# Attention scores on four quarters of the matmul array, with two PSUM banks for each unit

### What does this kernel compute?

```python
# 16 heads of 64, chunks of CS = 64 tokens
attn = einsum('bhcqd,bhckd->bhcqk', q, k) * SCALE      # inside each chunk
attn = where(mask, -65000.0, attn)                     # causal
attn = softmax(attn)
out_local = einsum('bhcqk,bhckd->bhcqd', attn, v)
cross = sigmoid(einsum('bhcsd,bhcd->bhcs', q, cum_k) * SCALE)
out = out_local + cross[..., None] * cum_v * 0.5       # cum_*: sums of earlier chunks' means
```

### What was edited?

A unit's scores now fill the first half of each bank of `PVt` (even units) or `SS` (odd units), one bank for each head. Four of the 64x64 matmuls follow each other on the four corners of the array: the head sets the rows, the parity of the chunk pair the columns. The mask seeds, maximum, subtraction and exponential read the new layout with the same number of elements; the operand of `pv` follows it. Because the gates share `PVt` with unit 6, their matmuls now wait for that unit's exponential instead of an earlier block's eviction; they stand behind v piece 7 instead of before it, and ScalarE does the exponential of unit 7 and the eviction of v piece 7 before the four gate functions instead of between them.

```diff
+        def unit_ps(f):
+            return (PVt, SS)[f % 2][:].rearrange("p (h w) -> p h w", h=2)[:, :, 0:256]
+        def unit_rows(f):
+            return unit_ps(f).rearrange("p h (s k) -> p h s k", k=64)
...
-                for c in range(8):
-                    for hp in range(2):
-                        rows = slice(hp * 64, hp * 64 + 64)
-                        mm = te.matmul(SS[rows, so + c * 64:so + c * 64 + 64],
-                                       qT[rows, f, c * 64:c * 64 + 64],
-                                       kT[rows, f % 2, c * 64:c * 64 + 64],
-                                       start=False, stop=True, skip_group_check=True)
+                for s in range(4):
+                    for g in range(2):
+                        c = s // 2 * 4 + g * 2 + s % 2
+                        for hp in range(2):
+                            rows = slice(hp * 64, hp * 64 + 64)
+                            mm = te.matmul(unit_rows(f)[g * 64:g * 64 + 64, hp, s],
+                                           qT[rows, f, c * 64:c * 64 + 64],
+                                           kT[rows, f % 2, c * 64:c * 64 + 64],
+                                           start=False, stop=True, skip_group_check=True)
...
             def gates(b):
                 te.wait_ge(s_glh, 4 * b + 4)
-                if b > 0:
-                    te.wait_ge(s_aev, 4 * b - 1)
+                te.wait_ge(s_exp, 8 * b + 7)
...
-                                    PT[par * 64:par * 64 + 64, f, i4, hp * 64:hp * 64 + 64],
+                                    PT[par * 64:par * 64 + 64, f, hp * 2 + i4 // 2,
+                                       i4 % 2 * 64:i4 % 2 * 64 + 64],
...
                 v_piece(b, 6)
+                v_piece(b, 7)
                 gates(b)
-                v_piece(b, 7)
...
                 evict_v(6)
+                exp_unit(7)
+                evict_v(7)
                 sc.wait_ge(s_gate, b + 1)
                 a_step.up(sc.activation(gate, gate, AF.Relu, bias=gcl[:, 0:1]))
                 sc.wait_ge(a_step.sem, a_step.n)
                 a_step.up(sc.activation(gate, gate, AF.Exp, scale=-GS, bias=gcl[:, 1:2]))
-                exp_unit(7)
-                evict_v(7)
...
-                    d_step.up(v.tensor_reduce(smx[:].unsqueeze(2), s3, axis=AX.X, op=MAX))
+                    d_step.up(v.tensor_reduce(by_row(smx[:]).unsqueeze(3), s4, axis=AX.X, op=MAX))
```

More of the change, by code:

```diff
@@ L264, in expand, with by_row @@
                 m.unsqueeze(1).unsqueeze(3).broadcast_to((128, 4, 8, 16)), MULT)
+        def unit_ps(f):
+            return (PVt, SS)[f % 2][:].rearrange("p (h w) -> p h w", h=2)[:, :, 0:256]
+        def unit_rows(f):
+            return unit_ps(f).rearrange("p h (s k) -> p h s k", k=64)
+        def by_row(t):
+            return t.rearrange("p (h s) -> p h s", h=2)
         def bank(d):
@@ L404, in scores @@
                 te.wait_ge(s_ev, EMPTIED["k", b, f][1])
-                so = f % 2 * 512
                 if u < 2:
-                    te.matmul(SS[:, so:so + 512].rearrange("p (c k) -> p c k", k=64), idn[:],
-                              maskneg.unsqueeze(1).broadcast_to((128, 8, 64)),
-                              start=True, stop=False, skip_group_check=True)
+                    for hp in range(2):
+                        te.matmul(unit_rows(f)[:, hp], idn[:],
+                                  maskneg.unsqueeze(1).broadcast_to((128, 4, 64)),
+                                  start=True, stop=False, skip_group_check=True)
                 else:
                     te.wait_ge(s_seed, u - 1)
-                for c in range(8):
-                    for hp in range(2):
-                        rows = slice(hp * 64, hp * 64 + 64)
-                        mm = te.matmul(SS[rows, so + c * 64:so + c * 64 + 64],
-                                       qT[rows, f, c * 64:c * 64 + 64],
-                                       kT[rows, f % 2, c * 64:c * 64 + 64],
-                                       start=False, stop=True, skip_group_check=True)
+                for s in range(4):
+                    for g in range(2):
+                        c = s // 2 * 4 + g * 2 + s % 2
+                        for hp in range(2):
+                            rows = slice(hp * 64, hp * 64 + 64)
[3 more added lines that the diff above has]
+                                           start=False, stop=True, skip_group_check=True)
                 mm.then_inc(s_smm, 1)
@@ L681, in exp_unit @@
                         sc.wait_ge(s_pt[(f - PBUF) % 8], 16 * (b + (f >= PBUF)))
-                    sc.activation(P[:, u % PBUF, :], SS[:, f % 2 * 512:f % 2 * 512 + 512], AF.Exp,
-                                  scale=SCALE).then_inc(s_exp, 1)
+                    sc.activation(P[:, u % PBUF, :].rearrange("p (h w) -> p h w", h=2), unit_ps(f),
+                                  AF.Exp, scale=SCALE).then_inc(s_exp, 1)
                 def seed(f):
-                    sc.copy(SS[:, f % 2 * 512:f % 2 * 512 + 512].rearrange("p (c k) -> p c k", k=64),
-                            maskneg.unsqueeze(1).broadcast_to((128, 8, 64))).then_inc(s_seed, 1)
+                    sc.copy(unit_rows(f), maskneg.unsqueeze(1).unsqueeze(1).broadcast_to(
+                        (128, 2, 4, 64))).then_inc(s_seed, 1)
                 def evict_v(f):
@@ L882, in soft_sub @@
                     u = 8 * b + f
-                    s3 = SS[:, f % 2 * 512:f % 2 * 512 + 512].rearrange("p (c k) -> p c k", k=64)
+                    s4 = unit_rows(f)
                     v.wait_ge(s_smm, u + 1)
@@ L887, in soft_sub @@
                         v.wait_ge(s_sub, u)
-                    d_step.up(v.tensor_reduce(smx[:].unsqueeze(2), s3, axis=AX.X, op=MAX))
+                    d_step.up(v.tensor_reduce(by_row(smx[:]).unsqueeze(3), s4, axis=AX.X, op=MAX))
                     v.wait_ge(d_step.sem, d_step.n)
-                    v.tensor_tensor(s3, s3, smx[:].unsqueeze(2).broadcast_to((128, 8, 64)),
+                    v.tensor_tensor(s4, s4, by_row(smx[:]).unsqueeze(3).broadcast_to((128, 2, 4, 64)),
                                     SUB).then_inc(s_sub, 1)
```

### What does the profiler show before the change?

One profiled execution on the slowest core, in us unless ns is written; L12 is line 12 of the kernel. 1 busy time (PEld: TensorE's weight loads), 2 busy tenths in 40 slices (PEclk: granted clock), 3 DMA queues, 4 the chain that ended last, 5 costly groups with the idle time before them and its releaser, 6 DMA issues.

```text
span 376.4 us, 8536 instructions; the slowest of 8 cores (372.4 to 376.4 us)
## 1 busy us (share of the span) xinstructions
PE 351.9 (94%) x2790; PEld 168.1 (45%) x2790; DVE 245.7 (65%) x435; ACT 188.1 (50%) x369; POOL 206.6 (55%) x160
## 2 busy tenths in 40 slices
PE   4697899998699899999999999999999999999994
PEld 3454644444344344444544444444444444445442
DVE  4875587487656566467758684577456554685886
ACT  2885455553360265747810256657901667544450
POOL 2897069746179168694282047755390455840292
PEclk9699999999899999999999999999999999999998
DMA  7999999999835017342766022224164122324147
GB/s 206 304 171 150 149 140 168 121 170 180 154 57 103 9 34 124 76 95 43 144 146 212 7 44 56 44 57 79 37 141 167 30 46 42 71 44 169 30 80 283
DMA packets 79227, 41.23 MB, mean 110 GB/s; under 512 B 60368, under 2 KB 74960, under 8 KB 79184
## 3 DMA queue, kind: packets, MB, share of 16 engines
q1 hardware_dynamic: 63680, 28.98, 36.2%
q0 software_dynamic: 15504, 11.70, 22.2%
HBM read 26.16 MB, written 8.39 MB: 92 GB/s over the span
## 4 chain that ended last, share of the span: by engine, by line
PE 80%; DMA 5%; issue 5%; DVE 4%; POOL 3%; ACT 1%; DVEq 0%; POOLq 0%; ACTq 0%; SPq 0%
PE D L346 18%; PE D L379 14%; PE D L387 14%; PE D L398 13%; PE D L368 11%; DMA PT<-P 4%; PE SS L416 3%; POOL stage L982 2%; PE D L502 2%; PE PVt L462 1%; PE SS L490 1%; DMA lnf<-stage 1%; DMA ln2t<-gab_in 1%; DVE x_sb L796 1%; PE SS L475 1%
## 5 line engine op out<-in xcount | busy, mean ns | idle before, releaser
L987 POOL TENSOR_TENSOR x_sb<-x_sb,bias_sb 128x1024 f32<-128x1024 f32 x32 | 75.2, 2352 | 21.4 <-ACT stage L644 17.8
L982 POOL TENSOR_SCALAR stage<-x_sb,negm,rstd 128x1024 bf16<-128x1024 f32 x42 | 50.2, 1197 | 58.6 <-ACT rstd L623 58.2
L1002 POOL TENSOR_TENSOR P<-P,smr 128x512 bf16<-128x512 bf16 x32 | 33.4, 1043 | 73.6 <-DVE smr L879 73.6
L398 PE MATMUL D<-wv,ln2t 128*128 128x512 bf16 x256 | 60.6, 379 | 0.0
L368 PE MATMUL D<-wo,qT 128*128 128x512 bf16 x256 | 57.5, 386 | 0.3
L387 PE MATMUL D<-ln2t,wqk 128*128 128x512 bf16 x240 | 57.0, 380 | 0.0
L379 PE MATMUL D<-ln2t,wqk 128*128 128x512 bf16 x240 | 56.7, 379 | 0.0
L888 DVE TENSOR_REDUCE smx<-SS 128x8 f32<-128x512 f32 x32 | 22.1, 691 | 44.1 <-PE SS L416 43.9
L702 ACT CAST qT<-D 128x512 bf16<-128x512 f32 x32 | 18.5, 578 | 57.7 <-PE D L379 53.0
L368 PEld LDWEIGHTS D<-wo,qT 128*128 128x128 bf16 x256 | 25.1, 99 | 31.2 <-issue 2.6
L709 ACT CAST kT<-D 128x512 bf16<-128x512 f32 x32 | 18.8, 586 | 39.4 <-PE D L387 38.0
(11 more groups left out here) (108 smaller groups left out, 467.5 us busy)
## 6 DMA issues: line engine op xcount, KB each, us to landing
y_out<-x_sb SPq DMA_DIRECT2D x16, 512.0 KB, 2.8
x_sb<-x_in SPq DMA_DIRECT2D x10, 512.0 KB, 9.3
wqk<-w_qk POOLq DMA_DIRECT2D x4, 1024.0 KB, 18.9
x_sb<-x_in POOLq DMA_DIRECT2D x6, 512.0 KB, 9.5
wv<-w_v POOLq DMA_DIRECT2D x2, 1024.0 KB, 21.1
wo<-w_out POOLq DMA_DIRECT2D x4, 512.0 KB, 21.6
bias_sb<-bias_in SPq DMA_DIRECT2D x1, 512.0 KB, 7.3
PT<-P SPq DMA_TRANSPOSE x32, 2.5
```

Of the source, the lines that this page charges most:

```text
L398: mm = te.matmul(bank(d), ln2t[:, i, i4 * 128:i4 * 128 + 128], wv[:, i, half * 512:half * 512 + 512], start=i == 0, stop=i == 7)
L982: g.tensor_scalar(stage[:, k % 3, :], xs(t), negm[:, m:m + 1], rstd[:, m:m + 1], ADD, MULT).then_inc(s_n[which], 1)
L987: g.tensor_tensor(xs(t), xs(t), bias_sb[:], ADD).then_inc(s_b1 if which == "n1" else s_b3, 1)
L1002: g.tensor_tensor(p3, p3, smr[:, u % 2].unsqueeze(2).broadcast_to((128, 8, 64)), MULT).then_inc(s_pn, 1)
```

### How long did it take before?

| | before |
|---|---|
| time, median of 3 runs | 378.61 us (377.96 to 381.86) |
| profiled execution: time, span of the slowest core | 377.9 us, 376.4 us |
| PE busy | 351.9 us, 94% of the span |
| DVE, ACT, POOL busy | 245.7, 188.1, 206.6 us |
| share of the chain that ended last on PE | 80% |
| PE's waits on the gate matmuls' input (`glh`) | 0.6 us in all, 2 times |
| longest waits of PE after the start-up | 2.8 us for the transpose `PT<-P`, once; 1.4 us for `lnf<-stage`, once |

### Faster or slower?

Change in run time: -1.1%.

| | before | after |
|---|---|---|
| time, median | 378.28 us (377.78 to 381.86, 4 runs) | 375.21 us (373.63 to 376.24, 4 runs) |
| profiled execution: time, span of the slowest core | 377.9 us, 376.4 us | 376.24 us, 374.7 us |
| PE busy | 351.9 us | 348.3 us |

The kernel got faster: the medians differ by 3.1 us, where 4.8 us had been forecast. The ratio of the runs is 0.9889, which is 4.2 us (it is not the quotient of the two medians), with a 95% interval of 0.9843 to 0.9935; 4.8 us, a ratio of 0.987, lies inside it.

The account below looks back on a forecast made before the run. TensorE, busy for 94% of the span, was taken to bound the kernel. From 378.6 us, 4.2 us for the scores and 0.6 us for the gates were subtracted, giving about 373.8 us, with a range of 372.0 to 377.0 us.

Parts of the forecast that it names:

- 8.2 ns a start: Score matmuls on four corners: start at the pv product's rate, 8.2 ns each, so 16 start within 0.125 us.
- The scores' term: A unit's 16 score matmuls on TensorE: about 0.12 us saved a unit, 3.9 to 4.5 us over 32 units.
- the smaller of the two sizes: Saving per unit's scores: about 0.12 us, against up to 0.14 us if four steps of 35 ns count.
- The gates' term: Gates behind v piece 7 no longer wait for their input: 0.35 us in one block, 0.6 us over the kernel.
- The gates were to come 1.75 us later and their chain to end half a microsecond later: Gates behind v piece 7: ScalarE chain ends about half a microsecond later; msig, 1.2 us ahead of pv, should stay hidden.
- The slower side: Scores keep their old rate; msig, 1.75 us later, makes TensorE wait 0.5 us before pv in four blocks: about 380 us.

### Why was the prediction right, and where its terms were off?

**The main cause.** The kernel got faster because TensorE starts a unit's sixteen 64x64 score matmuls in four steps instead of eight. A corner of the array takes one of them in some 32 ns (53 ns for the first step): before, the two corners in use started pairs over 242 ns; now four corners start fours over 116 ns. A unit's hold on TensorE fell from 0.38 to 0.25 us. That the second PSUM bank is not what quickens them was shown by writing a unit's matmuls as two groups of eight, each on two corners, with a wait between the groups: the first eight started over 116 ns with a bank for each head and with one bank for both, and the kernel took 389.55 and 388.82 us (ratios 1.0259 and 1.0263). Not shown is whether four corners would keep their pace in a single bank. The forecast had taken the rate from the products with v, which already went round four corners, with two banks as well, and the rate carried over: 8.2 ns a start was forecast, and the fifteen starts behind the first take 0.32 - 0.198 = 0.12 us, 8.1 ns each.

The Trainium skill's page TensorEngine Tiling (Array Packing), Key Properties, has it that different tiles load weights and multiply in parallel, and the trace agrees (four weight loads and four matmuls, each kind started within 10 ns). Its Gotcha 1 says that different row tiles can't access the same PSUM bank at once; here, with that wait and one bank, two heads on different row tiles, writing different partitions of the bank, started 4 ns apart (169.290 and 169.294) at the pace of two banks, as they do in every unit of the kernel before, so the measurement decides against it for this case.

**The scores' term, 3.9 to 4.5 us and taken as 4.2, came out at 3.8 us:** a unit saves 0.12 us, the smaller of the two sizes that the forecast had, and there are 32. With the new scores alone, gates ahead as before, only 3.3 us of it showed: on cores without a stall the way from one block's last scores to the next's was shorter than before by 0.78 to 0.84 us, and the way behind the last block's scores by nothing. Seven units of eight count there. What the eighth saves was waited out at the gates, whose input comes from VectorE no earlier than before: they started 2.64 us behind the last scores, and 2.62 us before the change.

**The gates' term, 0.6 us, came out at about 1.0 us.** With the gates put back ahead of the last v piece, the distances from one block's last scores to the next's, or to the end, grew by 0.14, 0.64, 0.25 and 0.48 us, 1.5 us in all. Of this 0.5 us is what the last unit's scores save in four blocks, and moving the gates sets it free. The other 1.0 us was there before the change, and the forecast saw 0.6 of it, since it took the idle time that the profile shows, which begins only at the modelled end of the matmul ahead. From start to start, the gates follow the last v matmul after 0.31 us where nothing is waited for; before the change it was 0.42, 0.03 and 0.28 us more in the last three blocks. The chunk sums behind them, which use v piece 7, stood another 0.07 us behind in each of these blocks: 1.04 us after the start of the `ffn` piece ahead of them (172.44 and 173.48), now 0.97 us (173.25 and 174.22). Before the change, in the second block:

```profile
167.54 0.44 PE L416 MATMUL SS<-kT,qT 64*64 64x64 bf16 x16
...
172.44 1.03 PE L346 MATMUL D<-ws,lnf 128*128 128x512 bf16 x4
173.48 0.62 PE L438 MATMUL PVt<-v_sb,cst 128*32 128x256 bf16 x16
```

So one term was 0.4 us too large and the other 0.4 us too small. That the sum fits to the tenth, 4.8 us forecast and 4.8 us on cores without a stall, is luck: the two errors cancel.

**The gates were to come 1.75 us later and their chain to end half a microsecond later.** Counted from the start of the last scores, the gates came 1.2 us later (2.62 and 3.81 us) and the last function of their chain ended 0.8 us later (6.96 and 7.72 us). Since pv now starts sooner, the distance from the chain's end to pv shrank more, from 4.07 us (174.50 and 178.57) to 2.69 us (176.62 and 179.31). Before the change:

```profile
173.92 0.58 ACT L732 ACTIVATE PVt<-PVt 128x512 f32<-128x512 f32 x1
```

It stayed hidden, as forecast, since msig stands behind two other VectorE operations: VectorE comes to it at 177.39, 0.77 us after the chain has ended, and it still ends 1.24 us before pv.

**The slower side did not come:** the two-bank layout has the new pace, and pv waits for nothing new.

**The time, 373.8 us forecast and 375.21 us measured.** On cores without a stall the kernel is as much shorter as forecast. What is missing, 1.4 us, is within the interval of the measured ratio (0.9843 to 0.9935), and in the profiled executions it goes by which core comes last. The cores pass from the first block to the second in 84.2 to 90.2 us in one execution, and the slowest sets the time. The windows of the fastest core, 366.9 us, and then of the slowest, 374.7 us, in that execution (from and to, length, PE's busy time and instructions, the granted clock as a share of full speed, then DMA share and GB/s):

```profile
88.00:100.00 12.00, 11.85 (x182) 1.00 0.54 161
100.00:118.00 18.00, 14.69 (x68) 1.00 0.49 88
118.00:135.00 17.00, 16.98 (x108) 1.00 0.19 16
```

```profile
88.00:92.30 4.30, 2.39 (x68) 1.00 1.43 173
92.30:93.40 1.10, 1.00 (x14) 1.00 0.41 79
93.40:97.60 4.20, 4.20 (x14) 0.59 1.04 329
...
125.50:128.00 2.50, 2.50 (x7) 0.51 0.00 0
```

and the slowest core's timeline in those windows:

```profile
92.40 0.28 PE L490 MATMUL SS<-PT,v_sb 64*64 64x64 bf16 x10 [2.01 <-issue]
...
94.91 1.91 PE L358 MATMUL D<-wr,lnf 128*128 128x512 bf16 x4
...
124.06 1.42 PE L358 MATMUL D<-ws,lnf 128*128 128x512 bf16 x4 [2.89 <-DMA lnf<-stage]
125.27 1.91 PE L358 MATMUL D<-wd,lnf 128*128 128x512 bf16 x4
```

After standing idle for 2.01 and 2.89 us the engine was granted 0.59 and 0.51 of its clock in the windows shown, for the most part the lower of its two levels, 1.2 GHz, and four matmuls took 1.91 us instead of 1.03. The fastest core had 1.00 throughout. The kernel before has such cores too (85.2 to 89.3 us for the same passage), and a second measurement of the unaltered change gave 374.57 against 379.07 us, 4.5 us and a ratio of 0.9886 (0.9863 to 0.9908), which holds the forecast's 0.987. Why one core is granted less after an idle time that another core has too (a wait of 3.2 us on the same transfer) stays open.

### What carries over to other kernels?

Where small matmuls follow each other, count the corners of the array that they use in turn: here the pace was one matmul per corner and step of some 32 ns, so 64x64 work on two corners left half the rate unused. Take the rate of the new form from a place in the same trace that already has it. When TensorE gets quicker, look for the next thing it waits for, here VectorE's input to the gates: a saving and a nearby wait have to be sized together. And a wait is best read from start to start, since the idle time that a profile shows can leave out part of it (0.55 of 0.73 us for the gates here).

### What was not expected of the hardware?

TensorE, by all that the records show, did not keep to the program's order across corners. With the sixteen matmuls written as eight on one diagonal and then eight on the other, the pairs started at 0, 27, 53, 79, 84, 111, 116 and 143 ns, two interleaved runs of the two-corner pace, and a unit held the stream for 0.27 us instead of 0.38. That the interleaved pairs are the second diagonal's is read from the spacing and from the lengths, since the records do not name the corner: the first four matmuls last 213 ns and the others 192 to 193, as where the program itself goes round four corners, and with two corners it is the first two. The Trainium skill's page TensorE: Matmul & The Clock Gate, The mechanism, says that weight loads are pulled ahead but matmuls start strictly in order; these starts do not fit that. A wait between the two groups of eight stopped it, at 0.46 us a unit.
